# One VectorE maximum over two PSUM banks in the cross attention of a decoder layer

**Profiler page.** One profiled execution on the slowest core, in us unless ns is written; L12 is line 12 of the kernel. 1 busy time (PEld: TensorE's weight loads), 2 busy tenths in 40 slices (PEclk: granted clock), 3 DMA queues, 4 the chain that ended last, 5 costly groups with the idle time before them and its releaser, 6 DMA issues.

```text
span 172.4 us, 3478 instructions; the slowest of 8 cores (165.7 to 172.4 us)
## 1 busy us (share of the span) xinstructions
PE 155.2 (90%) x1180; PEld 99.0 (57%) x1180; DVE 125.6 (73%) x327; ACT 110.9 (64%) x264; POOL 75.0 (44%) x138
## 2 busy tenths in 40 slices
PE   6988769977669968999999999999999999999993
PEld 2565547955625844676455544767654665355772
DVE  5947999648959878999998999689576501667230
ACT  4166999388373278798879577757687863834420
POOL 8965498947657958789821310440001000000000
PEclk9999997599785699999999999999999999999999
DMA  3899950251272025602424625001200000000000
GB/s 52 289 298 293 344 179 0 49 139 36 60 165 62 0 49 166 156 24 68 131 50 124 178 73 167 11 4 58 71 30 3 0 10 28 0 0 0 0 30 30
DMA packets 9987, 14.77 MB, mean 86 GB/s; under 512 B 1793, under 2 KB 8337, under 8 KB 9297
## 3 DMA queue, kind: packets, MB, share of 16 engines
q1 hardware_dynamic: 9969, 14.55, 29.8%
HBM read 11.49 MB, written 2.88 MB: 83 GB/s over the span
## 4 chain that ended last, share of the span: by engine, by line
PE 61%; DMA 13%; ACT 9%; DVE 8%; issue 4%; SPq 3%; POOL 0%; POOLq 0%; ACTq 0%; DVEq 0%
PE L L711 8%; PE T L621 8%; PE S L594 7%; PE O L635 7%; DMA qs<-q_parts 6%; PE L L691 5%; PE L L514 4%; DMA wvo<-in_wvo 4%; PE L L681 3%; DMA q_parts<-q_part 2%; DVE mx L1425 2%; PE T L691 2%; PE S L681 2%; PE L L701 2%; PE L L582 2%
## 5 line engine op out<-in xcount | busy, mean ns | idle before, releaser
L1425 DVE TENSOR_REDUCE mx<-S 128x2 f32<-128x512 f32 x64 | 41.7, 685 | 7.8 <-PE S L594 7.4
L916 ACT ACTIVATE pr<-T 128x512 f32<-128x512 f32 x64 | 36.0, 594 | 7.2 <-PE T L621 6.4
L594 PE MATMUL S<-ks,qs 125*128 125x256 bf16 x128 | 23.9, 284 | 2.8 <-DVE mx L1425 1.2
L621 PE MATMUL T<-qs,ks 128*128 128x256 bf16 x128 | 22.3, 274 | 1.7 <-DMA qs<-mT 1.2
L594 PEld LDWEIGHTS S<-ks,qs 125*128 125x128 bf16 x128 | 11.0, 102 | 12.1 <-DVE mx L1425 5.6
L635 PE MATMUL O<-pr,vaug 128*32 128x256 f32 x256 | 16.9, 385 | 0.1
L621 PEld LDWEIGHTS T<-qs,ks 128*128 128x128 bf16 x128 | 10.7, 97 | 9.9 <-DMA qs<-mT 3.3
L711 PE MATMUL L<-w,e 128*128 128x256 f32 x64 | 15.1, 381 | 0.2 <-ACT e L976 0.2
L711 PEld LDWEIGHTS L<-w,e 128*128 128x128 f32 x64 | 11.8, 190 | 2.8 <-issue 1.0
L691 PE MATMUL L<-w,xnT 128*128 128x512 f32 x24 | 11.6, 606 | 0.7 <-ACT s_sb L960 0.7
L486 PE MATMUL S<-y_out 128*128 128x512 bf16 x32 | 10.0, 437 | 1.3 <-POOL y_out L1053 1.3
(11 more groups left out here) (214 smaller groups left out, 329.6 us busy)
## 6 DMA issues: line engine op xcount, KB each, us to landing
w<-in_w SPq DMA_DIRECT2D x3, 1024.0 KB, 14.0
ks<-k_parts SPq DMA_DIRECT2D x12, 192.0 KB
qs<-q_parts SPq DMA_DIRECT2D x8, 288.0 KB
k_parts<-c_part SPq DMA_DIRECT2D x12, 64.0 KB, 2.9
q_parts<-q_part SPq DMA_DIRECT2D x12, 64.0 KB, 2.0
o_scratch<-o_sb SPq DMA_DIRECT2D x6, 128.0 KB, 2.1
num_den<-o_scratch SPq DMA_DIRECT2D x12, 64.0 KB
x_tiles<-in_x SPq DMA_DIRECT2D x4, 128.0 KB, 7.8
```

The lines of the kernel that those rows point to most:

```text
L594: last = nc.tensor.matmul(s_bank[h % 2][:, qc * D:(qc + 1) * D], qs[0:MAX_ROW, b % RING, HEADS[h], qc * P:(qc + 1) * P], ks[0:MAX_ROW, b % ...
L621: last = nc.tensor.matmul(t_bank[h % 2][:, lc * D:(lc + 1) * D], ks[:, b % RING, HEADS[h], lc * P:(lc + 1) * P], qs[:, b % RING, HEADS[h], ...
L916: nc.scalar.activation(pr[:, h // 4, h % 4, :, :].rearrange("p l q -> p (l q)"), t_bank[h % 2][:], ACT.Exp, scale=SCALE_X).then_inc(exp_do ...
L1425: nc.vector.tensor_reduce(mx[:, b, 2 * HEADS[h]:2 * HEADS[h] + 2], s_bank[h % 2][:].rearrange("p (c l) -> p c l", c=2), AX_X, ALU.max).the ...
```

**Timings so far.**

| what | value |
|---|---|
| device time, median of 3 runs (lowest to highest) | 173.13 us (171.64 to 174.61) |
| profiled execution: its own time | 174.2 us |
| profiled execution: span of the slowest core | 172.4 us |
| spans of the 8 cores | 165.7 to 172.4 us |
| busy TensorE (PE) / weight loads (PEld) | 155.2 us / 99.0 us |
| busy VectorE (DVE) / ScalarE (ACT) / GpSimd (POOL) | 125.6 us / 110.9 us / 75.0 us |
| largest shares of the chain that ended last | PE 61%, DMA 13%, ACT 9%, DVE 8% |

**Computes.**

```python
x = x + attn(layernorm(x), ...)      # 16 heads, penalties on the scores, softmax, projection
x = x + xattn(layernorm(x), ctx, ctx, gamma)
x = x + ffn(layernorm(x), ...)       # 8 experts of 128, the best two of each token

def xattn(q, k, v, gamma):           # q: (64, 64, 256), 8 heads of 8 of the 64 rows each
    qh, kh, vh = (a.reshape(B, 8, 8, 256) for a in (q, k, v))
    qk = einsum('bhdq,bhdl->bhql', qh, kh) / sqrt(8)
    sm = softmax(qk, axis=-1)
    return gamma * einsum('bhql,bhdl->bhdq', sm, vh).reshape(B, 64, 256)
```

**Change tried.** S0 and S1 become the two halves of one PSUM tensor, S01. cross_max takes the maxima of two heads at once, 1,024 elements a partition, and so runs 32 times instead of 64; cross_scores waits for it at the first head of a pair only, and the counts on max_done are halved. The order of the steps of all engines in START is new; of its rows only those of the maxima and the scores are shown.

```diff
 START = {
...
     "cross_max": [
-        40, 42, 43, 44, 45, 46, 47, 48, 51, 52, 53, 54, 55, 57, 59, 60,
-        62, 63, 65, 68, 69, 71, 72, 73, 74, 75, 78, 80, 81, 82, 83, 84,
-        86, 87, 88, 89, 90, 92, 93, 97, 99, 101, 104, 105, 107, 108, 109, 111,
-        114, 115, 116, 117, 118, 119, 120, 122, 123, 127, 128, 129, 130, 132, 135, 136,
+        39, 41, 42, 43, 47, 48, 50, 52, 54, 58, 60, 62, 64, 66, 67, 68,
+        70, 71, 73, 76, 79, 83, 85, 87, 90, 91, 92, 95, 98, 99, 102, 104,
     ],
...
     "cross_scores": [
-        59, 61, 62, 63, 64, 66, 67, 68, 70, 71, 74, 75, 78, 79, 83, 84,
-        89, 90, 93, 97, 98, 101, 102, 104, 106, 108, 111, 116, 120, 122, 124, 126,
-        130, 131, 135, 136, 139, 143, 144, 149, 156, 157, 161, 164, 167, 169, 171, 172,
-        176, 181, 184, 186, 189, 190, 194, 196, 197, 202, 205, 208, 212, 215, 217, 221,
+        58, 59, 61, 62, 65, 66, 67, 68, 71, 72, 74, 75, 78, 79, 83, 84,
+        89, 90, 94, 95, 100, 101, 103, 104, 108, 109, 114, 116, 119, 120, 124, 125,
+        130, 131, 135, 136, 142, 143, 148, 149, 156, 157, 162, 163, 167, 168, 171, 172,
+        177, 180, 183, 185, 189, 190, 195, 197, 201, 203, 208, 210, 215, 216, 219, 220,
     ],
...
-        L0, L1, L2, S0, S1, T0b, T1b, O = (bank(n) for n in ("L0", "L1", "L2", "S0", "S1", "T0", "T1", "O"))
+        S01 = st.enter_context(nc.psum_tensor("S01", [P, 2 * 512], F32))
+        L0, L1, L2, T0b, T1b, O = (bank(n) for n in ("L0", "L1", "L2", "T0", "T1", "O"))
+        S0, S1 = S01[:, 0:512], S01[:, 512:1024]
...
-                if v >= 2:
-                    pe.wait_ge(max_done, v - 1)
+                if v >= 2 and h % 2 == 0:
+                    pe.wait_ge(max_done, v // 2)
...
-                pe.wait_ge(max_done, HX * B)
+                pe.wait_ge(max_done, HX // 2 * B)
...
-                pool.wait_ge(max_done, HX * (b + 1))
+                pool.wait_ge(max_done, HX // 2 * (b + 1))
...
-            def cross_max(b, h):
-                dve.wait_ge(s2_ready, HX * b + h + 1)
-                nc.vector.tensor_reduce(mx[:, b, 2 * HEADS[h]:2 * HEADS[h] + 2], s_bank[h % 2][:].rearrange("p (c l) -> p c l", c=2),
+            def cross_max(b, i):
+                dve.wait_ge(s2_ready, HX * b + 2 * i + 2)
+                first = HEADS[2 * i]
+                two_heads = mx[:, b, :].rearrange("p (h c) -> p h c", c=2)[:, first:first + 3:2, :]
+                nc.vector.tensor_reduce(two_heads, S01[:].rearrange("p (h c l) -> p h c l", h=2, c=2),
                                         AX_X, ALU.max).then_inc(max_done, 1)
...
-                    cross_max(*divmod(v, HX))
+                    cross_max(*divmod(v, HX // 2))
```

More of the change, by code:

```diff
@@ L62 @@
     "stats_x": [1, 5, 8, 9],
-    "normalise_x": [2, 7, 10, 24],
+    "normalise_x": [2, 7, 12, 24],
     "setup": [3],
@@ L66 @@
     "add_value_bias": [6],
[L67 to L80, removed]
+    "read_norms": [21, 28, 46, 63],
@@ L81 @@
+    "row_max0": [10, 19, 33, 51],
+    "subtract_max0": [13, 17, 27, 49],
+    "row_max1": [11, 20, 34, 55],
+    "differences": [14, 23, 33, 50],
+    "subtract_max1": [15, 20, 29, 51],
+    "row_abs": [17, 24, 45, 56],
+    "row_sum": [16, 25, 36, 65],
+    "row_z": [18, 27, 44, 61],
+    "row_sed": [22, 31, 49, 69],
+    "attended": [26, 35, 53, 72],
+    "stats_x1": [30, 40, 59, 78],
+    "queries": [32, 34, 55, 80],
+    "identity16": [37],
     "cross_max": [
[4 rows of a table removed]
-    ],
-    "residual2": [94, 68, 138, 144],
@@ L88 @@
[L88 to L100, removed]
@@ L101 @@
-    "context_hi": [5, 15, 26, 43],
-    "values": [12, 28, 38, 79],
-    "context_mid": [11, 25, 50, 88],
-    "order_weights": [8],
[L105 to L119, removed]
+        39, 41, 42, 43, 47, 48, 50, 52, 54, 58, 60, 62, 64, 66, 67, 68,
+        70, 71, 73, 76, 79, 83, 85, 87, 90, 91, 92, 95, 98, 99, 102, 104,
+    ],
+    "residual2": [74, 68, 107, 112],
+    "stats_x2": [75, 93, 108, 114],
+    "scale_x2": [81, 101, 109, 117],
+    "top_two": [82, 100, 113, 118],
@@ new lines @@
+    "expert_weights": [84, 103, 116, 119],
+    "hidden0": [86, 105, 120, 122],
+    "split_max": [40, 52, 58, 61, 65, 88, 96, 69],
+    "hidden1": [89, 106, 121, 123],
+    "centre_x2": [64, 94, 110, 115],
+    "residual3": [97, 111, 124, 125],
+    "rsqrt_x": [0, 3, 7, 14],
+    "evacuate_hT": [1, 10, 27, 53],
+    "evacuate_qk0": [2, 13, 35, 57],
+    "evacuate_qk1": [4, 16, 36, 58],
+    "context_hi": [5, 15, 30, 40],
+    "values": [6, 26, 44, 80],
+    "context_mid": [9, 31, 46, 73],
+    "order_weights": [8],
@@ new lines @@
+    "evacuate_scores0": [11, 18, 41, 61],
+    "evacuate_scores1": [12, 20, 42, 68],
+    "exp_plain": [17, 32, 48, 76],
+    "exp_scaled0": [19, 24, 45, 69],
+    "exp_scaled1": [21, 34, 50, 74],
+    "evacuate_probs0": [23, 28, 49, 79],
+    "logs": [22, 39, 59, 85],
+    "evacuate_probs1": [25, 38, 51, 81],
+    "row_weight": [29, 43, 66, 104],
+    "evacuate_aT": [33, 47, 70, 110],
+    "residual1": [29, 38, 57, 77],
+    "rsqrt_x1": [37, 52, 78, 118],
+    "query_hi": [None, 54, 82, 121],
@@ L120 @@
+    "query_mid": [None, 55, 86, 122],
+    "evacuate_max": [56, 77, 89, 99, 120, 131, 144, 157],
     "cross_exp": [
[4 rows of a table removed]
-    ],
[L126 to L130, removed]
[4 rows of a table added]
+    ],
+    "evacuate_sums": [75, 96, 111, 119, 139, 152, 169, 174],
+    "inverse_den": [107, 130, 156, 176],
+    "rsqrt_x2": [114, 141, 171, 180],
@@ L131 @@
+    "evacuate_xnT": [117, 146, 175, 179],
+    "second_weight": [123, 153, 178, 181],
     "silu": [124, 155, 177],
-    "evacuate_hhT0": [129, 163, 183, 187],
-    "evacuate_hhT1": [138, 168, 184, 188],
+    "evacuate_hhT0": [129, 164, 183, 187],
+    "evacuate_hhT1": [137, 168, 185, 188],
     "silu_table": [None, None, None, 182],
-    "silu_half0": [None, None, None, 185],
+    "silu_half0": [None, None, None, 184],
     "silu_half1": [None, None, None, 186],
     "keep_clock": [
-        0, 1, 2, 3, 4, 5, 6, 7, 8, 9, 10, 11, 12, 13, 14, 15,
-        16, 18, 19, 20, 22, 23, 27, 28, 32, 35, 36, 37, 40, 41, 44, 53,
-    ],
@@ L141 @@
-    "transpose_x": [17, 26, 43, 65],
-    "project_qk": [21, 30, 47, 69],
+        0, 1, 2, 3, 4, 5, 6, 7, 8, 9, 10, 11, 12, 13, 14, 16,
+        17, 18, 19, 20, 21, 23, 27, 30, 31, 34, 35, 38, 39, 41, 42, 52,
+    ],
+    "transpose_x": [15, 26, 44, 63],
+    "project_qk": [22, 32, 46, 69],
     "project_bv": [24],
[L144 to L148, removed]
@@ L149 @@
-    "times_v": [42, 54, 73, 114],
-    "transpose_att": [48, 56, 91, 145],
-    "project_out": [49, 58, 95, 151],
+    "project_v": [25, 33, 51, 102],
+    "scores": [28, 36, 54, 77],
+    "norms": [29, 48, 64, 106],
+    "transpose_probs0": [37, 43, 56, 93],
+    "transpose_probs1": [40, 50, 60, 98],
+    "times_v": [45, 53, 73, 112],
+    "transpose_att": [47, 55, 92, 147],
+    "project_out": [49, 57, 96, 152],
     "cross_scores": [
[4 rows of a table removed]
[4 rows of a table added]
     ],
-    "transpose_max": [72, 99, 113, 132, 162, 180, 203, 225],
+    "transpose_max": [70, 99, 113, 132, 161, 179, 202, 225],
@@ L176 @@
-    "expert_out1": [200, 240, 262, 266],
-    "gather_nd": [None, None, None, None, None, None, 246, 247],
[L178 to L198, removed]
[4 rows of a table added]
+    ],
+    "cross_sums0": [87, 118, 139, 154, 186, 206, 229, 243],
+    "cross_sums1": [97, 127, 144, 159, 193, 213, 235, 244],
@@ new lines @@
+    "transpose_xn": [158, 205, 245, 252],
+    "router": [160, 209, 248, 254],
+    "expert_gate0": [164, 218, 249, 256],
+    "expert_gate1": [165, 222, 250, 257],
+    "expert_value0": [169, 224, 251, 255],
+    "expert_value1": [174, 226, 253, 260],
+    "transpose_hh0": [176, 231, 258, 263],
+    "expert_out0": [182, 238, 261, 265],
+    "transpose_hh1": [191, 233, 259, 264],
+    "expert_out1": [198, 241, 262, 266],
+    "gather_nd": [None, None, None, None, None, None, 246, 247],
+    "fill_vaug": [3],
@@ new lines @@
+    "clear_ks": [0, 1, 4, 8, 9, 15],
+    "context_rest": [7, 13, 28, 32],
+    "cvalues": [10, 22, 35, 36, 38, 39, 42, 46],
+    "clear_qs": [2, 5, 11, 14, 45, 56],
+    "context_lo": [12, 21, 31, 53],
+    "entropy_terms": [16, 23, 44, 60],
+    "add_out_bias": [6, 30, 43, 54],
+    "row_parts": [18, 25, 47, 62],
+    "row_terms": [19, 26, 48, 63],
+    "query_rest": [None, 37, 57, 66],
+    "query_lo": [None, 41, 59, 67],
+    "load_ones": [6, 8, 14],
+    "store_k": [0, 1, 7, 26],
+    "load_k": [2, 5, 10, 28],
@@ L199 @@
+    "store_q": [3, 12, 19, 32],
+    "load_q": [4, 9, 13, 15, 21, 22, 33, 36],
+    "load_m": [11, 17, 20, 24, 30, 35, 37, 43],
+    "store_o": [16, 23, 27, 31, 39, 41],
+    "load_nd": [18, 25, 29, 34, 40, 42],
+    "store_out": [38, 44, 45, 46],
 }
@@ L1430, in split_max @@
                 part = [mp[:, b, 16 * i:16 * i + 16] for i in range(PARTS)]
-                dve.wait_ge(max_done, HX * (b + 1))
+                dve.wait_ge(max_done, HX // 2 * (b + 1))
                 if b >= 1:
```

**Forecast.** From about 60 us TensorE and VectorE were taken to bound the kernel together. With 2 us gained on VectorE and about 1 us given back in TensorE's waits, 172.3 us was forecast against 173.1, range 168.0 to 177.0 us.

**After the run.** Change in run time: +2.6%.

The kernel with the change takes 177.71 us (177.1 to 178.21) where the kernel before, run beside it, took 173.87 us: a ratio of 1.0256, with a 95% interval of 1.0172 to 1.0339. It is slower by nearly 4 us; whether by more than 2% the interval leaves open.

The account below looks back on a forecast made before the run.

Parts of the forecast that it names:

- 2 us gained while VectorE is full, about 1 us given back: Cross attention: 2 us saved on VectorE, about 1 us lost to TensorE's waits for whole pairs, giving 172.3 us.
- The saving on VectorE: Maxima of the cross attention: 0.05 to 0.16 us less a pair, over 32 pairs 1.6 to 5.1 us.
- no TensorE work goes away: After 60 us: no matmul is removed, so TensorE's work sets a floor that the change leaves where it is.
- need not bound: Cross attention: pair cycles total about 61 us against some 95 us, so they bound only where pairs follow closely.
- The shortest cycle of a pair: Cross attention: four matmuls (about 0.6 us), the maximum (1.21 us) and handovers, near 1.9 us in all.
- The other side: TensorE waits 0.36 us longer at 16 pairs, 5.8 us less 1.6 saved: about 177.3 us; slower by over 2%, 0.26.

**Why the prediction was wrong.**

The prediction was 172.3 us, within 2% of before, with a range of 168 to 177 us; the kernel took 177.7 us.

**The main cause.** The new order of the steps, which the change needs, costs most of the loss by itself. With the new order and the maxima taken head by head as before, the kernel took 177.8 us, against 173.7 us for the kernel before and 177.7 us for the whole change; with the same order and maxima, but the banks released only in pairs, it took 175.3 us. By the time, which is that of the slowest core, the order so costs 1.6 to 4.1 us of the nearly 4. By the mean of the eight cores' spans it costs 3.4 to 4 us of 5.2 (168.4 us before, 171.8 and 172.45 us with the new order, 173.6 us with the whole change). What the pair instruction adds in that order is less sure: nothing or 2.4 us by the time, 1.1 to 1.8 us by the mean span. It saves nothing. That the order alone and the whole change end at the same time is in part chance, for their slowest cores lost it in different places: with head by head maxima the first scores of that core came at 53.5 us, after 3.15 us of waiting for the load of the queries, and the gather of the last sequences 93.8 us later; with the whole change they came at 49.8 us, and the gather 96.4 us later (before, 49.1 and 94.4 us). The order was not a free choice beside it: with the pair instruction in the old order the kernel took 195.8 us. The change so pays for an order in which pairs can be hidden, and the shorter VectorE work doesn't repay it.

**The step that failed** is "I take 2 us gained while VectorE is full, about 1 us given back". The terms were taken for the instruction alone, as if the rest of the table kept its cost; the new order of all engines had no price in the sum. Nor did the 2 us show: with the banks released in pairs and the new order in both, the step from one-head maxima to the pair instruction made the stretch from the first cross scores to the gather 1.05 us longer (94.45 to 95.5) and the time 2.4 us longer (175.3 to 177.7). With the release in pairs, 0.45 us, that is 1.5 us of stretch lost, where the two terms had 1 us won. VectorE was as full as the gain needs for a part of the cross attention only: on the slowest core before it was busy for 8.95 to 9.74 us of each 10 from 70 to 110 us, and for 4.0 to 7.7 us from 110 to 150 us. (From 173.1 us the two terms give 172.1 us and not 172.3; nothing hangs on that.) In the profiled execution with one-head maxima and the new order the order's cost shows in two places: the first cross scores came at 49.05 us by the median of the cores, 2 us late, and the stretch from them to the gather of the last sequences took 94.0 us instead of 92.05. The late start belongs to the new sequence of the steps ahead of the cross attention: the four kernels with the old sequence there started the scores at 47.1 to 47.35 us, at a median granted clock of 0.95 to 1.00 in 20 to 40 us, the four with the new one at 47.65 to 49.65 us and 0.79 to 0.91.

The late start can be followed in the trace. The timeline of core 0 (start, length, engine, line, operation) before, in the first tile's self attention:

```profile
21.62 1.20 DVE L1364 TENSOR_REDUCE rows<-s_sb 128x16 f32<-128x1024 f32 x1
...
21.86 1.47 PE L540 MATMUL T<-kT,qT 32*64 32x128 f32 x32 [1.03 <-ACT ksq L830]
...
22.79 1.22 DVE L1368 TENSOR_REDUCE rows<-e 128x16 f32<-128x1024 f32 x1
...
23.92 0.60 PE L560 MATMUL L<-ident,e 128*128 128x128 f32 x4
...
25.64 0.66 PE L560 MATMUL L<-ident,e 128*128 128x128 f32 x4 [1.11 <-ACT e L861]
...
38.46 0.43 DVE L1421 TENSOR_TENSOR q_part<-q_rest,q_part 128x256 bf16<-128x256 f32 x1
```

and of core 0 with the change:

```profile
21.99 1.47 PE L540 MATMUL T<-kT,qT 32*64 32x128 f32 x32 [1.10 <-ACT ksq L830]
...
22.47 1.21 DVE L1364 TENSOR_REDUCE rows<-s_sb 128x16 f32<-128x1024 f32 x1
...
24.71 1.20 DVE L1368 TENSOR_REDUCE rows<-e 128x16 f32<-128x1024 f32 x1
...
25.11 1.11 PE L560 MATMUL L<-ident,e 128*128 128x128 f32 x4 [1.65 <-ACT e L861]
...
40.47 0.43 DVE L1421 TENSOR_TENSOR q_part<-q_rest,q_part 128x256 bf16<-128x256 f32 x1
```

VectorE takes the sum of the exponentials (L1368) at 24.71 us instead of 22.79, and the last part of the first queries (L1421), which the first scores need, at 40.47 us instead of 38.46. TensorE stood idle for 1.10 and 1.65 us here (1.03 and 1.11 us before), and its four transposes (L560) behind the second gap took 1.11 us where the same four took 0.60 us: they ran at the lower of the two clock levels, 1.2 instead of 2.4 GHz. In 24 to 28 us the mean granted clock of this core was 0.60 with the change and 1.00 before. On all cores the mean granted clock in 20 to 40 us was 0.66 to 0.91 with the change, and 1.00 on six of the eight before. How far the late start carries to the end depends on what follows. With the old early sequence put back into the changed kernel the scores started at 47.3 us, but the kernel took 180.9 us: on the core followed its head start was lost again by 75 us, with 2.8 us of waiting for the load of the first maxima and a lower clock. With the new early sequence in the kernel before they started at 49.1 us, and one run took 174.5 us, its cores on average 2.1 us longer than before (170.7 and 168.6 us). So by the mean span most of the loss is shown to be the order's as a whole; it wasn't shown to be that of one part, and what costs the 2 us within the cross attention wasn't tried.

**The saving on VectorE was of the predicted size and came to nothing.** The prediction had 1.6 to 5.1 us; the records show 41.7 us of maxima before and 39.0 us after, 2.7 us. The Trainium skill says, on its page "Vector Engine (DVE) Microarchitecture Reference", section "Measured stream behaviour on trn2", that built-in operations cost about 75 ns an instruction beside a rate by columns; 32 instructions less would be 2.4 us, an estimate by that page, and the trace's 2.7 us is near it. But VectorE's idle time ahead of the maxima rose by 3.6 us, from 7.4 to 11.0, more than was saved.

**That no TensorE work goes away was right, that pairs "need not bound" on average was only true of the new order.** The shortest cycle of a pair was put at 1.9 us, which 95 us have room for, and the shortest one on a core with the change is 1.92 us. In the old order with the pair instruction a pair took 3.1 us on average on the slowest core; in one turn of 4 us TensorE had 2 us of other work between the two heads that the maximum needs together. There the release in pairs alone, with one-head maxima, cost 10.4 us, and the instruction that also waits for both heads another 11.7 us (184.1 to 195.8). In the new order the two heads stand next to each other, TensorE has other work behind them, and the release in pairs lengthened the stretch by 0.45 us, the pair instruction by another 1.05 us. The new order's timeline, core 0 with the change, shows how:

```profile
75.43 0.61 PE L594 MATMUL S<-ks,qs 125*128 125x256 bf16 x4
...
75.88 1.89 PE L526 MATMUL L<-wvo,hT 128*128 128x256 f32 x8
76.08 1.22 DVE L1427 TENSOR_REDUCE mx<-S 128x4 f32<-128x1024 f32 x1
...
77.61 0.60 PE L594 MATMUL S<-ks,qs 125*128 125x256 bf16 x4
```

The same projection (L526) that stood between two heads of a pair now stands behind both, and runs while VectorE reads. The Trainium skill's page "PSUM — Partial Sum Buffer", section "Summary: rules for kernel authors", advises a different bank for the matmul that runs while PSUM is read. The runs show what such a bank is worth here: holding the matmuls back until both banks had been read cost 10.4 us where the order had counted on one at a time.

**The other side.** The prediction's way to a slower kernel, 16 longer waits of TensorE for whole pairs, gave 177.3 us, near the measured 177.7, and that is luck. Waits are there (1.2 us before, 4.3 us in 7 waits after), but they alone don't explain the time: with one-head maxima in the new order the slowest core waited 0.9 us for them, and the kernel took 177.8 us.

**What to carry to other kernels.**

An instruction over two banks removes the second buffer: before pricing the shorter instruction, look at what stands in the producer's order between the two halves and behind them, since that work has to cover the whole read. Where a change comes with a new order of all engines, price the order as a change of its own, and measure it alone with the old instruction; here it was most of the loss by the mean of the cores. Where the time is that of the slowest core, compare that mean too: two kernels can end together and lose their time in different places. An earlier start is worth nothing until the next wait is known: the old early steps brought the first scores 2.3 us forward, and the kernel took 180.9 us; on the core followed, TensorE then stood 2.8 us for the load of the maxima.

**What the runs showed of the hardware.**

A maximum over two banks that writes its four results to two separate places took 1220 ns; the reduction of 128x1024 contiguous elements of an SBUF tile to 16 results took 1210 ns. Beside that reduction, crossing the bank and the strided result cost nothing to speak of. And a new order of steps lowered the granted clock in a stretch (0.79 instead of 1.00 in 20 to 40 us, median of the cores) in which the kernel works on the same first tiles, on core 0 with gaps of 1.10 and 1.65 us in TensorE's work where there had been 1.03 and 1.11 us.
